# Token-choice stages: gates widened by DMA through memory, down products one unit behind, small loads before the stacks

## The chip, the cores and the metric

The kernel runs on all 8 cores of one Trainium2 chip, each with 1,024 tokens (4 sequences of 256, width 128). The metric is the device time of the slowest core, the median of the runs. Lower is better.

## The reference, cut to what matters

The program is six blocks with residuals. The fourth and the sixth are the mixture below (stages `d` and `f`).

```
h = layernorm(x)
probs = softmax(h @ router_w)                 # 8 experts
gates = probs where in the top 2 of 8, else 0
shared = gelu(h @ shared_up) @ shared_down    # 128 -> 512 -> 128
routed = sum_e gates[:, e] * (gelu(h @ up[e]) @ down[e])
x = x + 0.5 * (shared + routed + h)
```

## The kernel before

Every token passes all nine experts (the shared one first). A unit is one expert on 512 of the 1,024 tokens, so a stage has 18 units. A product in full precision is three TensorE products of rounded parts and remainders (`three`): 12 for up and 12 for down in each unit. ScalarE takes Gelu and rounds; VectorE multiplies hidden values by the gates and forms the remainders. Gates lie with tokens on partitions; TensorE turns them, and for each routed unit one product spreads a gate row over 128 partitions in PSUM. TensorE's order is up(m), spread(m), down(m - 2). In stage `d` the expert weights also come from memory through two raw buffers, and all loads share SyncE's queue.

Of the kernel before, what the change touches and what calls it, by code (L numbers as in the profile page):

```python
# [19 lines left out]
P = 128  # L20
# [85 lines left out]
def keep_warm(pe, T, bank, count, columns=512):  # L106


    for _ in range(count):
        pe.matmul(bank[:, 0:columns], T["sel"][:, 0, 0, 0:P], T["sel"][:, 0, 0, 0:columns], start=True, stop=True)  # L110
# [139 lines left out]

def top2_gates(dve, chain, act_sems, nc, T, n, gate):

    lg, prio = T["logits"], T["prio"]
    red = n.sb("red", [P, 2, TILES])
    left, key, hot = (n.sb(k, [P, TILES, E]) for k in ("left", "key", "hot"))
    softmax_experts(chain, (*act_sems, dve), nc, T, red)
    for place in range(2):
        among = left if place else lg
        chain(dve.tensor_reduce(red[:, 0, :], among[:, :, :], AX.X, ALU.max))
        chain(dve.tensor_tensor(key[:, :, :], among[:, :, :], bcast(red[:, 0, :], E), ALU.is_equal))  # L260

        chain(dve.tensor_tensor(key[:, :, :], key[:, :, :], prio[:, :].unsqueeze(1).to_broadcast([P, TILES, E]), ALU.mult))
        chain(dve.tensor_reduce(red[:, 1, :], key[:, :, :], AX.X, ALU.max))
        chain(dve.tensor_tensor(hot[:, :, :], key[:, :, :], bcast(red[:, 1, :], E), ALU.is_equal))

        chain(dve.scalar_tensor_tensor(left[:, :, :], hot[:, :, :], -2.0, among[:, :, :], ALU.mult, ALU.add))
    chain(dve.tensor_scalar(key[:, :, :], left[:, :, :], 0.0, 0.5, ALU.is_lt, ALU.mult))
    chain(dve.tensor_tensor(gate, key[:, :, :], lg[:, :, :], ALU.mult))

# [155 lines left out]
def load_stack(sp, S, k):  # L425

    if k >= 2:
        sp.wait_ge(S["s_wl"], k - 1)
    raw, done = S["raw"][k % 2], S["s_raw"][k % 2]
    sp.dma_start(raw[:, 0, :], S["weights"][k][0]).then_inc(done, 16)  # L430
    sp.dma_start(raw[:, 1, :].rearrange("p (c d) -> p c d", c=FC), S["weights"][k][1]).then_inc(done, 16)


def token_choice(nc, tag, T, router, S, first_time, pool_late=None, loads=()):

# [6 lines left out]
    with ExitStack() as ctx:  # L442
# [9 lines left out]
        gates = n.sb("gates", [P, TILES, E])  # L452
        gate_parts = n.sb("gate_parts", [P, TILES, 2, E])
        gT = n.sb("gT", [2 * E, UNITS, UW], F32R)
        both = n.sb("both", [2 * E, E], F32R)
        ps_h = n.ps("ps_h", [P, FC, UW])
# [4 lines left out]
        s_lg, s_lgc = n.sem("logits_ready"), n.sem("logits_stored")  # L461
        s_c, s_in, s_out, s_parts, s_both = (n.sem(k) for k in ("chain", "shifted", "exp_done", "gate_parts_ready", "rows_of_expert"))
        s_turn, s_gT, s_spread = n.sem("gates_turned"), n.sem("gates_stored"), n.sem("gates_spread")
        s_up, s_gelu, s_gated, s_hi, s_lo = ([n.sem(f"{k}{half}") for half in range(2)]
                                             for k in ("up_done", "gelu_done", "h_gated", "h_hi", "h_lo"))
        s_down, s_yT, s_back = n.sem("down_done"), n.sem("y_stored"), n.sem("y_turned")
        block = ctx.enter_context(nc.Block())
# [4 lines left out]
        @block.sync  # L472
        def _(sp):
            if first_time:
                for k in range(2, NE):
                    load_stack(sp, S, k)
                    if k == 3:
                        for dst, src, done in loads:
                            sp.dma_start(dst, src).then_inc(done, 16)

        @block.gpsimd
        def _(pool):
            for u in range(UNITS):
                layernorm_rstd(pool, T, tmp, s_var, s_rstd, tiles(u), u)
            pool.tensor_tensor(both[:, :], ident[0:2 * E, 0:E], ident[0:2 * E, E:2 * E], ALU.add).then_inc(s_both, 1)
            if pool_late:
                pool_late(pool)

        @block.tensor
        def _(pe):  # L490
# [28 lines left out]
            def turn_gates():  # L519
                pe.wait_ge(s_parts, 1)  # L520
                for i in range(UNITS):
                    for t in range(UT):
                        ins = pe.transpose(ps_g[0:2 * E, i, t * P:(t + 1) * P],
                                           gate_parts[:, i * UT + t, :, :].rearrange("p k e -> p (k e)"), ident[:, :])
                    ins.then_inc(s_turn, 1)

            def spread_gates(m):
                e, i = divmod(m, UNITS)
                if m >= SHARED + 2:
                    pe.wait_ge(s_gated[1], m - SHARED - 1)  # L530
                else:
                    pe.wait_ge(s_both, 1)
                    pe.wait_ge(s_gT, i + 1)
                pe.matmul(ps_g[:, m % 2, :], both[:, e - 1:e].to_broadcast([2 * E, P]), gT[:, i, :], start=True, stop=True).then_inc(s_spread, 1)  # L534

# [10 lines left out]

            keep_warm(pe, T, ps_h[:, 0, :], 8)
            turn_x(0)
            keep_warm(pe, T, ps_h[:, 0, :], 2)
            turn_x(1)  # L550
            route(0)
            keep_warm(pe, T, ps_h[:, 0, :], 1)
            route(1)
            for m in range(NU + 2):
                if m < NU:
                    up(m)
                if m == SHARED:
                    turn_gates()
                if SHARED <= m < NU:
                    spread_gates(m)  # L560
                if m >= 2:
                    down(m - 2)
            for i in range(UNITS):
# [7 lines left out]
        def _(act):  # L571
# [35 lines left out]
            for m in range(NU + 1):  # L607
                if m >= 1:
                    round_h(m - 1)
                if m < NU:  # L610
                    gelu(m)
                if m == SHARED:
                    for i in range(UNITS):
                        act.wait_ge(s_turn, i + 1)
                        act.activation(gT[:, i, :], ps_g[0:2 * E, i, :], ACT.Copy).then_inc(s_gT, 1)
                if first_time and m % 2 == 0 and m // 2 + 2 < NE:
                    round_weights(m // 2 + 2)
            for i in range(UNITS):
# [4 lines left out]
        def _(dve):  # L623
# [6 lines left out]
            def apply_gate(m):  # L630
                dve.wait_ge(s_spread, m - SHARED + 1)
                for half in range(2):
                    dve.wait_ge(s_gelu[half], m + 1)
                    part = h[m % 2][:, HALVES[half], :]
                    dve.tensor_tensor(part, part, ps_g[:, m % 2, :].unsqueeze(1).to_broadcast([P, FC // 2, UW]), ALU.mult).then_inc(s_gated[half], 1)  # L635

# [23 lines left out]
            dve.wait_ge(s_lgc, UNITS)  # L660
            top2_gates(dve, chain, (s_in, s_out), nc, T, n, gates[:, :, :])
            chain(dve.tensor_copy(gate_parts[:, :, 0, :].bitcast(F32R), gates[:, :, :]))
            dve.tensor_tensor(gate_parts[:, :, 1, :], gates[:, :, :], gate_parts[:, :, 0, :], ALU.subtract).then_inc(s_parts, 1)
            if first_time:
                rest_of_weights(1, slice(1, 2))
            for m in range(NU + 1):
                if m >= 1:
                    rest_of_h(m - 1)
                if SHARED <= m < NU:
                    apply_gate(m)  # L670
                if first_time and m % 2 == 1 and m // 2 + 2 < NE:
                    rest_of_weights(m // 2 + 2, slice(0, 2))
                if m == SHARED + 1:
                    dve.wait_ge(s_xn, UNITS)
                    dve.scalar_tensor_tensor(x[:, :, :], xn[:, :, :], 0.5, x[:, :, :], ALU.mult, ALU.add)
            for i in range(UNITS):
                dve.wait_ge(s_back, i + 1)
                ts = slice(i * UT, (i + 1) * UT)
                dve.tensor_tensor(x[:, ts, :], ps_g[:, i, :].rearrange("p (t d) -> p t d", d=D), x[:, ts, :], ALU.add)  # L679

# [956 lines left out]
def program(nc, A, out):  # L1637

    with ExitStack() as ctx:
# [113 lines left out]

        token_choice(nc, "d", T, router1, S, True, prepare_layer1, [(*pair, s_l1) for pair in layer1_loads])
        with ExitStack() as c:
# [3 lines left out]
            project_and_mlp(nc, "em", T, a_all, mlp)  # L1759
        token_choice(nc, "f", T, router1, S, False)  # L1760

        with nc.Block() as block:
            @block.sync
            def _(sp):
                sp.dma_start(out.rearrange("b (c p) d -> p (b c) d", p=P), T["x"][:, :, :]).then_inc(s_out, 16)
                sp.wait_ge(s_out, 16)

# [28 lines left out]
```

## Time and profile before

| what | value |
|---|---|
| median of 3 runs | 708.67 us (706.92 to 712.04) |
| profiled execution, span of its slowest core | 708.65 us, 706.9 us |
| busy share PE, DVE, ACT, POOL | 81%, 69%, 52%, 19% |
| granted clock, mean of the core | 0.913 of 2.4 GHz |
| gate spread L534 in stage f | x16, 497 ns median |
| Gelu L581, rounding L591 (half a unit) | 1.01, 1.05 us |
| gate L635, remainder L644 (half a unit) | 1.21, 1.22 us |
| remainder of a stack L626 (once per two units, stage d) | 1.22 us |
| first up product of a stage | 299.41 us (d), 582.88 us (f) |
| first down product | 315.16 us (d), 597.61 us (f) |

Times are microseconds from the start of the span. PE is TensorE, DVE VectorE, ACT ScalarE, POOL GpSimd, SP SyncE. Matmuls overlap, so their spacing, not their length, is the pace.

### The profile page before, as it was taken

The page shows a single profiled execution, that of the slowest core. Times are in us where ns is not written, and L with a number is a line of the kernel's source. Part 1 is how long each engine was busy: PE and PEld are TensorE (multiplying, and loading weights), DVE is VectorE, ACT ScalarE, POOL GpSimd, SP SyncE. Part 2 cuts the span into 40 slices and gives each one's busy share as a digit, 9 for nine tenths or more (in the row PEclk, how much of TensorE's full clock was granted, in tenths as well). Part 3 has the DMA queues.
Part 4 walks back from the last instruction along what each step waited for, and adds up shares of the span by engine and source line. Part 5 has one row for each costly group of instructions (what it writes and reads, how often), then busy time and mean ns, then how long its engine had stood idle before and what let it go on. Part 6 is the DMA issues. An engine that isn't in the chain of part 4 may idle for free. (4 is left out here: it accounts for less than half of the span.)

```text
span 706.9 us, 10120 instructions; the slowest of 8 cores (696.0 to 706.9 us)
## 1 busy us (share of the span) xinstructions
PE 575.6 (81%) x3522; PEld 464.8 (66%) x3522; DVE 488.4 (69%) x1148; ACT 367.4 (52%) x562; POOL 137.4 (19%) x135
## 2 busy tenths in 40 slices
PE   2049977999950799789799996899995858999996
PEld 2039965777630798667577775788874746777774
DVE  3884857777638488576887767766756766877774
ACT  2335723776620475374767552566651416666553
POOL 3663636010011065100600005000003410000000
PEclk9998978999975699589999999999997958999999
DMA  6620000110000000152110000110100000000001
GB/s 171 163 75 1 2 0 16 31 32 24 9 0 0 1 1 1 31 95 81 46 55 7 0 1 0 31 32 17 31 2 0 1 0 1 0 1 0 1 1 30
DMA packets 23128, 17.54 MB, mean 25 GB/s; under 512 B 3519, under 2 KB 20435, under 8 KB 23078
## 3 DMA queue, kind: packets, MB, share of 16 engines
q1 hardware_dynamic: 23078, 16.89, 9.6%
q8 instruction: 29, 0.48, 0.3%
q14 instruction: 21, 0.17, 0.1%
HBM read 12.69 MB, written 0.52 MB: 19 GB/s over the span
## 5 line engine op out<-in xcount | busy, mean ns | idle before, releaser
L797 DVE CUSTOM_DVE_ANT_0 ec_sums<-ec_ps_s,k_within 128x256 f32<-128x256 f32 x128 | 48.3, 421 | 21.8 <-PE ec_ps_s L927 21.7
L591 ACT ACTIVATE f_hh<-f_h 128x1024 fp32r<-128x1024 f32 x36 | 36.2, 1055 | 39.0 <-PE f_ps_y L422 39.0
L791 DVE TENSOR_REDUCE b_mx<-b_ps_s 128x2 f32<-128x512 f32 x64 | 43.2, 687 | 19.0 <-PE b_ps_s L927 18.9
L644 DVE TENSOR_TENSOR f_hl<-f_h,f_hh 128x1024 fp32r<-128x1024 f32 x32 | 37.8, 1222 | 24.6 <-ACT f_hh L591 24.6
L644 DVE TENSOR_TENSOR d_hl<-d_h,d_hh 128x1024 fp32r<-128x1024 f32 x32 | 38.9, 1258 | 22.9 <-ACT d_hh L591 22.8
L1088 ACT ACTIVATE ec_pT<-ec_ps_t 128x512 f32<-128x512 f32 x64 | 38.1, 599 | 29.1 <-PE ec_ps_t L949 28.1
L591 ACT ACTIVATE d_hh<-d_h 128x1024 fp32r<-128x1024 f32 x36 | 36.4, 1055 | 30.3 <-PE d_ps_y L422 27.5
L1088 ACT ACTIVATE b_pT<-b_ps_t 128x512 f32<-128x512 f32 x64 | 38.0, 598 | 21.1 <-PE b_ps_t L940 20.4
L940 PE MATMUL b_ps_t<-b_qm,b_kz 128*128 128x256 f32 x128 | 36.0, 317 | 3.3 <-DVE b_qm L805 2.0
L635 DVE TENSOR_TENSOR f_h<-f_h,f_ps_g 128x1024 f32<-128x1024 f32 x32 | 37.5, 1215 | 1.4 <-PE f_ps_g L534 1.4
L635 DVE TENSOR_TENSOR d_h<-d_h,d_ps_g 128x1024 f32<-128x1024 f32 x32 | 37.5, 1214 | 1.5 <-PE d_ps_g L534 1.5
L940 PE MATMUL ec_ps_t<-ec_qm,ec_kz 128*128 128x256 f32 x128 | 35.9, 312 | 1.3 <-DVE ec_qm L805 0.9
L927 PE MATMUL b_ps_s<-b_kz,b_qs 128*128 128x256 f32 x128 | 32.9, 291 | 3.6 <-DMA b_kz<-b_ks 2.6
L420 PE MATMUL d_ps_h<-d_xh,k_stack_hi 128*128 128x512 f32 x72 | 30.5, 423 | 6.4 <-ACT d_h L581 6.4
L581 ACT ACTIVATE d_h<-d_ps_h 128x1024 f32<-128x1024 f32 x36 | 34.7, 1013 | 1.8 <-PE d_ps_h L422 1.8
L581 ACT ACTIVATE f_h<-f_ps_h 128x1024 f32<-128x1024 f32 x36 | 34.7, 1012 | 1.8 <-PE f_ps_h L422 1.8
L927 PE MATMUL ec_ps_s<-ec_kz,ec_qs 128*128 128x256 f32 x128 | 32.4, 286 | 2.6 <-DMA ec_kz<-ec_ks 1.5
L940 PEld LDWEIGHTS b_ps_t<-b_qm,b_kz 128*128 128x128 f32 x128 | 23.1, 188 | 12.9 <-ACT b_pT L1088 6.6
L420 PE MATMUL f_ps_h<-f_xh,k_stack_hi 128*128 128x512 f32 x72 | 29.8, 413 | 1.1 <-ACT f_h L581 1.1
L421 PE MATMUL d_ps_h<-d_xh,k_stack_lo 128*128 128x512 f32 x72 | 30.1, 418 | 0.0
L420 PE MATMUL d_ps_y<-d_hh,k_stack_hi 128*128 128x512 f32 x72 | 30.0, 417 | 0.0
L420 PE MATMUL f_ps_y<-f_hh,k_stack_hi 128*128 128x512 f32 x72 | 30.0, 417 | 0.0
(518 smaller groups left out, 1740.3 us busy)
## 6 DMA issues: line engine op xcount, KB each, us to landing
k_rawstack<-in_L_ffn_w SPq DMA_DIRECT2D x12, 256.0 KB, 4.7
k_rawstack<-in_L_ffn_routed_up SPq DMA_DIRECT2D x8, 256.0 KB, 3.2
k_rawstack<-in_L_ffn_routed_down SPq DMA_DIRECT2D x8, 256.0 KB, 3.8
b_kz<-b_ks SPq DMA_DIRECT2D x28, 64.0 KB, 2.0
ec_kz<-ec_ks SPq DMA_DIRECT2D x28, 64.0 KB, 2.0
k_va<-in_c_sel SPq DMA_DIRECT2D x2, 512.0 KB
w_raw<-in_L_ffn_w SPq DMA_DIRECT2D x4, 256.0 KB, 2.9
k_x<-in_L_attn_x SPq DMA_DIRECT2D x1, 512.0 KB, 3.9
```

The costliest lines, as they stand in the source:

```text
L420: pe.matmul(out, wa[cols], ma, start=first, stop=False)
L421: pe.matmul(out, wb[cols], ma, start=False, stop=False)
L581: act.activation(h[m % 2][:, HALVES[half], :], ps_h[:, HALVES[half], :], ACT.Gelu).then_inc(s_gelu[half], 1)
L591: act.activation(hh[m % 2][:, HALVES[half], :], h[m % 2][:, HALVES[half], :], ACT.Copy, scale=0.5 if m < SHARED else 1.0).then_inc(s_hi[ha ...
L635: dve.tensor_tensor(part, part, ps_g[:, m % 2, :].unsqueeze(1).to_broadcast([P, FC // 2, UW]), ALU.mult).then_inc(s_gated[half], 1)
L644: dve.tensor_tensor(dst, src, rounded.bitcast(F32), ALU.subtract).then_inc(s_lo[half], 1)
L791: ins = dve.tensor_reduce(mx[:, u, :], ps_s[:, head % 2, :, :], AX.X, ALU.max)
L797: ins = dve.tensor_tensor_reduce(sums[:, head % 2, c, :], ps_s[:, head % 2, c, :], dist["within"][:, c, :], 1.0, LOWEST, ALU.add, ALU.max, ...
L927: ins = pe.matmul(ps_s[:, head % 2, c, :], qs[n % 2][:, g, c * P:(c + 1) * P], kz[n % 3][:, g, h, :], start=True, stop=True)
L940: ins = pe.matmul(ps_t[:, head % 2, c, :], kz[n % 3][:, g, h, c * P:(c + 1) * P], qm[n % 2][:, g, :], start=c == 0 or dist is None, stop=d ...
L1088: act.activation(pT[:, head % (QUADS * HG), :, :], ps_t[:, head % 2, :, :], ACT.Exp, scale=SM_SCALE).then_inc(sem["probs"], 1)
```

## The change

The turned gates (8 rows of 1,024) are stored to memory, and each expert's row is read back with one DMA that writes it to all 128 partitions (512 KB), in two buffers in turn; the rounded and remainder parts of the gates and the spread products are gone. Down products run one unit behind the up products instead of two, and the gates are turned one unit earlier. In stage `d` the small loads for the next layer are issued after stack 2 and ahead of stack 3, and stacks are rounded in another place. More warming products run ahead of a stage. The result is stored in two halves from within stage `f`. GpSimd's late work in stage `d` waits for the first gated unit.

```diff
-            gate_parts / both / s_parts / s_both / s_spread
+        gT = n.sb("gT", [E, UNITS, UW])
+        wide = [n.sb("gates_wide", [P, UNITS, UW]), xT]
...
+            def widen_gates(r):
+                if r >= 2:
+                    sp.wait_ge(s_gated[0], UNITS * (r - 1))
+                    sp.wait_ge(s_gated[1], UNITS * (r - 1))
+                sp.dma_start(wide[r % 2][:, :, :].rearrange("p u w -> p (u w)"), gate_rows[r:r + 1, :].to_broadcast([P, UNITS * UW])).then_inc(s_wide[r % 2], 16)
             if first_time:
-                for k in range(2, NE):
-                    load_stack(sp, S, k)
-                    if k == 3:
-                        for dst, src, done in loads:
-                            sp.dma_start(dst, src).then_inc(done, 16)
+                load_stack(sp, S, 2)
+                for dst, src, done in loads:
+                    sp.dma_start(dst, src).then_inc(done, 16)
+                load_stack(sp, S, 3)
+            sp.wait_ge(s_gT, UNITS)
+            sp.dma_start(gate_rows[:, :], gT[:, :, :].rearrange("e u w -> e (u w)")).then_inc(s_rows, 16)
+            sp.wait_ge(s_rows, 16)
+            for r in range(E):
+                if first_time and 2 <= r and r + 2 < NE:
+                    load_stack(sp, S, r + 2)
+                widen_gates(r)
+            if store is not None:
+                for i in range(UNITS):
+                    sp.wait_ge(s_added, i + 1)
+                    sp.dma_start(store[0][:, tiles(i), :], x[:, tiles(i), :]).then_inc(store[1], 16)
+                sp.wait_ge(store[1], 16 * UNITS)
...
             if pool_late:
+                pool.wait_ge(s_gated[1], 1)
                 pool_late(pool)
...
-            keep_warm(pe, T, ps_h[:, 0, :], 8)
+            keep_warm(pe, T, ps_h[:, 0, :], 12)
...
-            keep_warm(pe, T, ps_h[:, 0, :], 1)
+            keep_warm(pe, T, ps_h[:, 0, :], 4)
             route(1)
-            for m in range(NU + 2):
+            for m in range(NU + 1):
                 if m < NU:
                     up(m)
-                if m == SHARED:
+                if m == SHARED - 1:
                     turn_gates()
-                if SHARED <= m < NU:
-                    spread_gates(m)
-                if m >= 2:
-                    down(m - 2)
+                if m >= 1:
+                    down(m - 1)
...
-                if first_time and m % 2 == 0 and m // 2 + 2 < NE:
-                    round_weights(m // 2 + 2)
+                if first_time and m % 2 == 0 and 2 <= m // 2 + 1 < NE:
+                    round_weights(m // 2 + 1)
...
             def apply_gate(m):
-                dve.wait_ge(s_spread, m - SHARED + 1)
+                r, i = divmod(m - SHARED, UNITS)
+                dve.wait_ge(s_wide[r % 2], 16 * (r // 2 + 1))
...
-                    dve.tensor_tensor(part, part, ps_g[:, m % 2, :].unsqueeze(1).to_broadcast([P, FC // 2, UW]), ALU.mult).then_inc(s_gated[half], 1)
+                    dve.tensor_tensor(part, part, wide[r % 2][:, i, :].unsqueeze(1).to_broadcast([P, FC // 2, UW]), ALU.mult).then_inc(s_gated[half], 1)
```

## Rows read from the trace of the kernel before

**Rows 1.** Timeline, stage f: start, us, engine, line, what.

```profile
641.20 0.50 PE L420 MATMUL f_ps_y<-f_hh,k_stack_hi 128*128 128x512 f32 x1
...
643.87 0.39 PE L422 MATMUL f_ps_y<-f_hl,k_stack_hi 128*128 128x512 f32 x1
...
646.68 0.39 PE L422 MATMUL f_ps_h<-f_xl,k_stack_hi 128*128 128x512 f32 x1
...
647.42 0.50 PE L420 MATMUL f_ps_y<-f_hh,k_stack_hi 128*128 128x512 f32 x1
```

**Rows 2.** Timeline: SyncE's queue and ScalarE in stage d, the last store.

```profile
318.45 10.71 SPq L479 DMA_DIRECT2D k_bqk<-in_L_attn_bq  x1
...
337.18 1.06 ACT L574 ACTIVATE k_stack_hi<-k_rawstack 128x1024 fp32r<-128x1024 f32 x1 [8.86 <-DMA k_rawstack<-in_L_ffn_routed_down]
...
702.55 0.40 SPq L1765 DMA_DIRECT2D out<-k_x  x1
```

**Rows 3.** The page's DMA issues: KB each, us to landing.

```profile
k_x<-in_L_attn_x SPq DMA_DIRECT2D x1, 512.0 KB, 3.9
```

More of the change, by code:

```diff
@@ L248, in softmax_experts, with top2_gates @@
     chain(dve.tensor_tensor(lg[:, :, :], lg[:, :, :], bcast(red[:, 1, :], E), ALU.mult))
-def top2_gates(dve, chain, act_sems, nc, T, n, gate):
+def top2_gates(dve, chain, act_sems, nc, T, n, gate, s_gates):
     lg, prio = T["logits"], T["prio"]
@@ L267, in top2_gates @@
     chain(dve.tensor_scalar(key[:, :, :], left[:, :, :], 0.0, 0.5, ALU.is_lt, ALU.mult))
-    chain(dve.tensor_tensor(gate, key[:, :, :], lg[:, :, :], ALU.mult))
+    dve.tensor_tensor(gate, key[:, :, :], lg[:, :, :], ALU.mult).then_inc(s_gates, 1)
 def gates_expert_choice(nc, tag, T, ahead):
@@ L431, in load_stack, with token_choice @@
     sp.dma_start(raw[:, 1, :].rearrange("p (c d) -> p c d", c=FC), S["weights"][k][1]).then_inc(done, 16)
-def token_choice(nc, tag, T, router, S, first_time, pool_late=None, loads=()):
+def token_choice(nc, tag, T, router, S, gate_rows, first_time, pool_late=None, loads=(), store=None):
     x, mean, rstd, ident = T["x"], T["mean"], T["rstd"], T["ident"]
@@ L452, in token_choice @@
         gates = n.sb("gates", [P, TILES, E])
-        gate_parts = n.sb("gate_parts", [P, TILES, 2, E])
-        gT = n.sb("gT", [2 * E, UNITS, UW], F32R)
-        both = n.sb("both", [2 * E, E], F32R)
+        gT = n.sb("gT", [E, UNITS, UW])
+        wide = [n.sb("gates_wide", [P, UNITS, UW]), xT]
         ps_h = n.ps("ps_h", [P, FC, UW])
@@ L461, in token_choice @@
         s_lg, s_lgc = n.sem("logits_ready"), n.sem("logits_stored")
-        s_c, s_in, s_out, s_parts, s_both = (n.sem(k) for k in ("chain", "shifted", "exp_done", "gate_parts_ready", "rows_of_expert"))
-        s_turn, s_gT, s_spread = n.sem("gates_turned"), n.sem("gates_stored"), n.sem("gates_spread")
+        s_c, s_in, s_out, s_gates = (n.sem(k) for k in ("chain", "shifted", "exp_done", "gates_ready"))
+        s_turn, s_gT, s_wide = n.sem("gates_turned"), n.sem("gates_stored"), [n.sem(f"gates_wide{b}") for b in range(2)]
+        s_rows = n.sem("gates_in_memory")
         s_up, s_gelu, s_gated, s_hi, s_lo = ([n.sem(f"{k}{half}") for half in range(2)]
                                              for k in ("up_done", "gelu_done", "h_gated", "h_hi", "h_lo"))
-        s_down, s_yT, s_back = n.sem("down_done"), n.sem("y_stored"), n.sem("y_turned")
+        s_down, s_yT, s_back, s_added = n.sem("down_done"), n.sem("y_stored"), n.sem("y_turned"), n.sem("x_added")
         block = ctx.enter_context(nc.Block())
@@ L484, in _ @@
                 layernorm_rstd(pool, T, tmp, s_var, s_rstd, tiles(u), u)
-            pool.tensor_tensor(both[:, :], ident[0:2 * E, 0:E], ident[0:2 * E, E:2 * E], ALU.add).then_inc(s_both, 1)
             if pool_late:
+                pool.wait_ge(s_gated[1], 1)
                 pool_late(pool)
@@ L519, in turn_gates @@
             def turn_gates():
-                pe.wait_ge(s_parts, 1)
+                pe.wait_ge(s_gates, 1)
                 for i in range(UNITS):
                     for t in range(UT):
-                        ins = pe.transpose(ps_g[0:2 * E, i, t * P:(t + 1) * P],
-                                           gate_parts[:, i * UT + t, :, :].rearrange("p k e -> p (k e)"), ident[:, :])
+                        ins = pe.transpose(ps_g[0:E, i, t * P:(t + 1) * P], gates[:, i * UT + t, :], ident[:, :])
                     ins.then_inc(s_turn, 1)
[L527 to L534, printed above, removed]
             def down(m):
@@ L611, in _ @@
                     gelu(m)
-                if m == SHARED:
+                if m == SHARED - 1:
                     for i in range(UNITS):
                         act.wait_ge(s_turn, i + 1)
-                        act.activation(gT[:, i, :], ps_g[0:2 * E, i, :], ACT.Copy).then_inc(s_gT, 1)
-                if first_time and m % 2 == 0 and m // 2 + 2 < NE:
-                    round_weights(m // 2 + 2)
+                        act.activation(gT[:, i, :], ps_g[0:E, i, :], ACT.Copy).then_inc(s_gT, 1)
+                if first_time and m % 2 == 0 and 2 <= m // 2 + 1 < NE:
+                    round_weights(m // 2 + 1)
             for i in range(UNITS):
@@ L660, in _ @@
             dve.wait_ge(s_lgc, UNITS)
[L661 to L665, printed above, removed]
+            top2_gates(dve, chain, (s_in, s_out), nc, T, n, gates[:, :, :], s_gates)
             for m in range(NU + 1):
@@ L668, in _ @@
                     rest_of_h(m - 1)
+                if first_time and m == 1:
+                    rest_of_weights(1, slice(1, 2))
                 if SHARED <= m < NU:
                     apply_gate(m)
-                if first_time and m % 2 == 1 and m // 2 + 2 < NE:
-                    rest_of_weights(m // 2 + 2, slice(0, 2))
+                if first_time and m % 2 == 0 and 2 <= m // 2 + 1 < NE:
+                    rest_of_weights(m // 2 + 1, slice(0, 2))
                 if m == SHARED + 1:
@@ L678, in _ @@
                 ts = slice(i * UT, (i + 1) * UT)
-                dve.tensor_tensor(x[:, ts, :], ps_g[:, i, :].rearrange("p (t d) -> p t d", d=D), x[:, ts, :], ALU.add)
+                dve.tensor_tensor(x[:, ts, :], ps_g[:, i, :].rearrange("p (t d) -> p t d", d=D), x[:, ts, :], ALU.add).then_inc(s_added, 1)
 def attention(nc, tag, T, W, dist, result, residual, beside=None):
@@ L1752, in prepare_layer1 @@
             distance_rows(pool, Chain(pool, s_w1), neg, bias, attn1, dist, T)
-        token_choice(nc, "d", T, router1, S, True, prepare_layer1, [(*pair, s_l1) for pair in layer1_loads])
+        token_choice(nc, "d", T, router1, S, A["gate_rows"][0], True, prepare_layer1, [(*pair, s_l1) for pair in layer1_loads])
         with ExitStack() as c:
@@ L1759, in program @@
             project_and_mlp(nc, "em", T, a_all, mlp)
[L1760 to L1766, printed above, removed]
+        token_choice(nc, "f", T, router1, S, A["gate_rows"][1], False, store=(out.rearrange("b (c p) d -> p (b c) d", p=P), s_out))
 def kernel(**inputs):
@@ L1791 @@
     out = nc.dram_tensor("out_0", (BATCH, SEQ, D), F32, kind="ExternalOutput").ap()
+    aps["gate_rows"] = nc.dram_tensor("gate_rows", (2, E, TILES * P), F32, kind="Internal").ap()
     program(nc, aps, out)
```

## The prediction

> Where the change acts, the two token-choice stages, TensorE sets the pace. One unit of stage f lasts 647.42 - 641.20 = 6.22 us. The unbroken run of 12 products from 643.87 to 646.68 is 0.234 us each, so the 24 products of a unit need 5.62 us, and the gate spread between up and down costs the other 0.60 us [rows 1]. That spread goes: 16 units x 0.60 = 9.6 us per stage, 19 us in both.
>
> Down products one unit behind start the down chain earlier. They leave about 7 us from the first half of up to its down; Gelu, gate, rounding and remainder of a half are 1.0 + 1.2 + 1.05 + 1.2 us by the table, so no wait in the steady part. VectorE's 4.9 us per unit, 5.5 with its share of the weights in stage d, stays just under 5.62.
>
> In stage d the queue was stuck 10.7 us on a small load, and ScalarE waited 8.9 us for stack 4 [rows 2]; the small loads go earlier, so that wait (about 7 us of TensorE time) goes.
>
> New is the path of the first gates: store, then a widened 512 KB row, some 2 + 4 us [rows 3]. It comes late for the first gated unit: about 2 us in f, about 6 us in d, where it queues behind the small loads and stack 3, with perhaps 1.5 us of low clock behind it. The last down unit waits 0.7 us per stage. The extra warming products cost about as much as an earlier full clock gives. The last store is split and leaves from within the stage: 1 us of the 4.4 from its issue to the end of the span [rows 2].
>
> Sum: 19 + 7 + 1 - 2 - 7.5 - 1.4 = 16 us, and about 3 us from down products that fill waits at the start of both stages: 708.7 - 19 = 690.
>
> The strongest way to end slower: wide rows and stacks share one queue, and if each of the 16 rows lands 1.7 us too late, 27 us of waits make it 717.
>
> I predict 690 us, range 683 to 699; faster by over 1% 0.90, within 1% 0.07, slower by over 1% 0.03.

## The result, and the profile after

The changed kernel takes 688.26 us (median of 4 runs, 687.13 to 688.64), the kernel before 709.61 us beside it; the ratio is 0.9704, interval 0.9673 to 0.9734. It is faster by 21 us. In some executions, of either kernel, the cores of one die show a lower clock and take longer; times and ratios here are of the others alone.

The page of the changed kernel: span, the shares of TensorE and VectorE, and the two rows of the slices that show clock and DMA.

```profile
span 686.9 us, 10095 instructions; the slowest of 8 cores (682.1 to 686.9 us)
...
PE 552.7 (80%) x3504; PEld 457.0 (67%) x3504; DVE 492.5 (72%) x1144; ACT 375.0 (55%) x562; POOL 145.0 (21%) x133
...
PEclk9999997999985589889699999999999788999999
DMA  6521000111000000043232200010100000211001
```

The unit of stage f that answers to [rows 1], from the timeline. Between the last up product and the first down product now lies the ordinary distance of two products, 0.23 us instead of 0.74, and from up to up a unit takes 643.50 - 637.89 = 5.61 us instead of 6.22.

```profile
637.89 0.39 PE L420 MATMUL f_ps_h<-f_xh,k_stack_hi 128*128 128x512 f32 x1
...
640.47 0.39 PE L422 MATMUL f_ps_h<-f_xl,k_stack_hi 128*128 128x512 f32 x1
640.70 0.39 PE L420 MATMUL f_ps_y<-f_hh,k_stack_hi 128*128 128x512 f32 x1
...
643.27 0.39 PE L422 MATMUL f_ps_y<-f_hl,k_stack_hi 128*128 128x512 f32 x1
643.50 0.39 PE L420 MATMUL f_ps_h<-f_xh,k_stack_hi 128*128 128x512 f32 x1
```

Stage d, which answers to [rows 2], from the timeline. SyncE is still held in the issue of a 0.5 KB load, now 13.5 us and earlier. Stack 3 and the store of the gates come behind it; the first widened row lands for VectorE at 326.79, after a wait of 14.13 us, and TensorE stands 12.43 us. When it starts again its products are 0.43 us apart for a while instead of 0.23. The last row is the split store, 4.6 us before the end of the span.

```profile
301.01 13.53 SPq L485 DMA_DIRECT2D k_bqk<-in_L_attn_bq  x1
...
316.46 0.70 SPq L431 DMA_DIRECT2D k_rawstack<-in_L_ffn_routed_down  x1
317.21 1.34 SPq L488 DMA_DIRECT2D gate_rows<-d_gT  x1
322.64 0.32 SPq L480 DMA_DIRECT2D d_gates_wide<-gate_rows  x1
...
326.79 2.36 DVE L645 TENSOR_TENSOR d_h<-d_h,d_gates_wide 128x1024 f32<-128x1024 f32 x2 [14.13 <-DMA d_gates_wide<-gate_rows]
...
331.47 0.79 PE L420 MATMUL d_ps_y<-d_hh,k_stack_hi 128*128 128x512 f32 x1 [12.43 <-DVE d_hl L654]
332.07 0.63 PE L421 MATMUL d_ps_y<-d_hh,k_stack_lo 128*128 128x512 f32 x1
332.49 0.63 PE L422 MATMUL d_ps_y<-d_hl,k_stack_hi 128*128 128x512 f32 x1
...
682.27 1.30 SPq L498 DMA_DIRECT2D out<-k_x  x2
```

The wide rows themselves are quick; this answers to [rows 3], from the page's DMA issues (KB each, us from issue to landing).

```profile
d_gates_wide<-gate_rows SPq DMA_DIRECT2D x4, 512.0 KB, 3.7
...
f_gates_wide<-gate_rows SPq DMA_DIRECT2D x4, 512.0 KB, 3.5
```

Where the time went, in us, from the traces of all kernels. "Head" is from the first layernorm statistics to the first up product of a stage, "body" from there to the start of the last down product, "row wait" VectorE's longest wait for a widened row in stage d. Each is the median of the eight cores.

| kernel | median, ratio to before | d head, body | d row wait | f head, body |
|---|---|---|---|---|
| before | 709.61 | 10.3, 122.7 | | 11.1, 116.3 |
| changed | 688.26, 0.9704 | 9.4, 118.6 | 14.0 | 9.4, 103.7 |
| old warming | 692.79, 0.9752 | 9.7, 118.9 | 13.6 | 11.1, 105.6 |
| spread by TensorE | 694.05, 0.9769 | 9.1, 113.4 | | 9.4, 113.4 |
| down two behind | 686.58, 0.9654 | 9.1, 117.3 | 14.4 | 9.4, 103.6 |
| six loads late | 678.00, 0.9540 | 9.4, 107.7 | 4.1 | 9.2, 103.9 |
| loads behind stack 3 | 704.47, 0.9920 | 9.6, 135.4 | 31.2 | 9.4, 103.7 |
| tables in 80 + 3 rows | 679.15, 0.9550 | 9.1, 106.4 | 4.0 | 9.3, 104.1 |

Stage f is 14.3 us shorter, stage d only 5.0, and the tail from the last down product to the end 1.4 (706.9 - 699.3 before, 686.9 - 680.7 after): 20.7 of the 21.3 us.

### The profile page after: what moved, and what is told of

It is laid out like the page before. It is cut to its first block and busy times, and to the rows that moved or that the text cites. A ratio compares the mean times of both kernels' runs of the same rounds, so it can differ in the third digit from the quotient of the medians.

```text
span 686.9 us, 10095 instructions; the slowest of 8 cores (682.1 to 686.9 us)
## 1 busy us (share of the span) xinstructions
PE 552.7 (80%) x3504; PEld 457.0 (67%) x3504; DVE 492.5 (72%) x1144; ACT 375.0 (55%) x562; POOL 145.0 (21%) x133
## 3 DMA queue, kind: packets, MB, share of 16 engines
q1 hardware_dynamic: 25430, 25.34, 12.7%
## 5 line engine op out<-in xcount | busy, mean ns | idle before, releaser
L590 ACT ACTIVATE f_h<-f_ps_h 128x1024 f32<-128x1024 f32 x36 | 36.6, 1027 | 16.4 <-PE f_ps_h L422 16.3
L590 ACT ACTIVATE d_h<-d_ps_h 128x1024 f32<-128x1024 f32 x36 | 36.5, 1026 | 15.1 <-PE d_ps_h L422 15.1
L600 ACT ACTIVATE f_hh<-f_h 128x1024 fp32r<-128x1024 f32 x36 | 38.0, 1061 | 7.0 <-DVE f_h L645 6.8
L645 DVE TENSOR_TENSOR d_h<-d_h,d_gates_wide 128x1024 f32<-128x1024 f32 x16 | 19.0, 1219 | 15.5 <-DMA d_gates_wide<-gate_rows 14.1
L1410 POOL TENSOR_SCALAR ce_spread<-k_time,ce_tg_sum 65x256 fp32r<-65x256 f32 x16 | 20.8, 1313 | 42.2 <-DVE ce_tg_sum L1462 30.9
L420 PE MATMUL d_ps_h<-d_xh,k_stack_hi 128*128 128x512 f32 x72 | 28.9, 402 | 0.6 <-ACT d_h L590 0.6
L948 PEld LDWEIGHTS ec_ps_t<-ec_qm,ec_kz 128*128 128x128 f32 x128 | 23.4, 189 | 9.0 <-ACT ec_pT L1096 6.6
L421 PE MATMUL d_ps_y<-d_hh,k_stack_lo 128*128 128x512 f32 x72 | 29.3, 407 | 0.0
```

What stands on the lines that cost most here:

```text
L420: pe.matmul(out, wa[cols], ma, start=first, stop=False)
L421: pe.matmul(out, wb[cols], ma, start=False, stop=False)
L590: act.activation(h[m % 2][:, HALVES[half], :], ps_h[:, HALVES[half], :], ACT.Gelu).then_inc(s_gelu[half], 1)
L600: act.activation(hh[m % 2][:, HALVES[half], :], h[m % 2][:, HALVES[half], :], ACT.Copy, scale=0.5 if m < SHARED else 1.0).then_inc(s_hi[ha ...
L948: ins = pe.matmul(ps_t[:, head % 2, c, :], kz[n % 3][:, g, h, c * P:(c + 1) * P], qm[n % 2][:, g, :], start=c == 0 or dist is None, stop=d ...
L1410: ins = eng.tensor_scalar(spread[:, e % RING, b, :], T["time"][:, :], tg_sum[:, 0, k:k + 1], None, ALU.is_equal)
```

## Experiments

All ratios are to the kernel before, run beside each on the same chip.

### The old warming

```diff
-            keep_warm(pe, T, ps_h[:, 0, :], 12)
+            keep_warm(pe, T, ps_h[:, 0, :], 8)
...
-            keep_warm(pe, T, ps_h[:, 0, :], 4)
+            keep_warm(pe, T, ps_h[:, 0, :], 1)
```

> The changed kernel with the old warming: 8 products at the start of a token-choice stage and 1 before the last router product, instead of 12 and 4. Theory (the unbroken warming brings the full clock forward): in the changed kernel the first up product comes 9.6 us after the first statistics of stage f and all ups run at the full clock; before it came after 11.0 us and 12 products ran at the low clock, 0.43 instead of 0.23 us apart. So each stage gets 3.7 us longer, the kernel 6 to 8 us, about 695.5 us. Rival (the warming costs what it gives, as predicted): within 1 us of 688.3.

Measured: 692.79 us, ratio 0.9752 (0.9722 to 0.9782), 0.5% over the changed kernel. Stage f (head and body) is 3.6 us longer in the median of its cores, as expected; stage d is only 0.7 us longer. There the first gate row comes at a time that the queue sets, so a core that starts its ups late has less to wait: the row wait is 8.6 to 11.2 us on the four cores whose head in d is 11.1 us, 16.0 to 16.7 us on the other four (8.4 us). The first up products of stage f on the slowest core, timelines, first with the old warming, then changed: 0.43 us apart with it, 0.24 without.

```profile
578.32 0.77 PE L420 MATMUL f_ps_h<-f_xh,k_stack_hi 128*128 128x512 f32 x1
578.90 0.63 PE L421 MATMUL f_ps_h<-f_xh,k_stack_lo 128*128 128x512 f32 x1
579.32 0.63 PE L422 MATMUL f_ps_h<-f_xl,k_stack_hi 128*128 128x512 f32 x1
```

```profile
576.82 0.48 PE L420 MATMUL f_ps_h<-f_xh,k_stack_hi 128*128 128x512 f32 x1
577.14 0.40 PE L421 MATMUL f_ps_h<-f_xh,k_stack_lo 128*128 128x512 f32 x1
577.38 0.40 PE L422 MATMUL f_ps_h<-f_xl,k_stack_hi 128*128 128x512 f32 x1
```

The theory holds for f; its sum for d was wrong, so the kernel is 3.4 us over the changed one by the ratios, where 6 to 8 were expected.

### The gates spread by TensorE again

```diff
-            widen_gates(r), the store of gate_rows, s_wide, s_rows
+            gate_parts, both, s_parts, s_both, s_spread as before
...
                 if m == SHARED - 1:
                     turn_gates()
+                if SHARED <= m < NU:
+                    spread_gates(m)
                 if m >= 1:
                     down(m - 1)
```

The first two lines name what goes and what comes back; the rest is code, cut.

> The changed kernel with the gates spread by TensorE again (rounded part and remainder, one product per unit between up and down), and no gates through memory; down one unit behind, the new warming and the new order of loads stay. Theory (the spread product takes 0.60 us of a TensorE-bound unit): a unit of stage f takes 6.2 us instead of 5.6, first up to last down of stage f goes from 104 us to 112.5 us. Stage d gets the same 9.9 us but loses the 12.4 us wait for the first gate row and the low clock after it, so d changes by -6 to -3 us; the kernel takes 691 to 694 us. Rival (the gain of stage f comes from down products one unit behind, the spread hides): stage f stays at 104 to 106 us and the kernel gets faster, below 684 us.

Measured: 694.05 us, ratio 0.9769 (0.9741 to 0.9797). The body of stage f is 113.4 us on every core, 9.7 us more than changed, where 16 x 0.60 gives 9.6. The body of stage d is 113.4 too: with no gate row to wait for, d falls from 118.6 although it carries the same 9.6 us more. The kernel is just over the 691 to 694 us that were expected. The timeline of stage f shows the product back in its place, 0.75 us from the last up to the first down product:

```profile
641.75 0.39 PE L422 MATMUL f_ps_h<-f_xl,k_stack_hi 128*128 128x512 f32 x1
642.07 0.50 PE L545 MATMUL f_ps_g<-f_gT,f_both 16*128 16x512 f32 x1
642.50 0.50 PE L420 MATMUL f_ps_y<-f_hh,k_stack_hi 128*128 128x512 f32 x1
```

The rival falls: with down one unit behind, the spread is not hidden.

### Down two units behind

```diff
-            for m in range(NU + 1):
+            for m in range(NU + 2):
...
-                if m >= 1:
-                    down(m - 1)
+                if m >= 2:
+                    down(m - 2)
```

> The changed kernel with down products two units behind again, all else as changed. Theory (TensorE-bound unit, its products take 5.6 us in either order): the pace of a unit stays 5.6 us, stage f from first up to last down stays within 1 us of 104 us, the kernel within 2 us of 688.3. Rival (the shorter distance is what lets the stage run at TensorE's pace): units of 5.9 us or more and the kernel over 693 us.

Measured: 686.58 us, ratio 0.9654 (0.9616 to 0.9692), an interval that overlaps that of the changed kernel. The body of f is 103.6 us against 103.7. The distance of the down products gives nothing net once the gates come by DMA. The timelines show why: one unit behind, TensorE waits 0.71 us before the down products of the last unit; two behind, it does not, but where the first gate row is waited for, two products are 0.90 to 2.34 us apart, by core, and at most 0.52 one behind. Whether two behind is a little better stays open.

### Six of the small loads late

```diff
-                for dst, src, done in loads:
+                for dst, src, done in loads[:14]:
                     sp.dma_start(dst, src).then_inc(done, 16)
...
                 widen_gates(r)
+                if first_time and r == 3:
+                    for dst, src, done in loads[14:]:
+                        sp.dma_start(dst, src).then_inc(done, 16)
```

> The changed kernel with only the last six of the small loads (the two of the bias tables, the two bias columns, the scale, the distance table) moved from ahead of stack 3 to behind the fourth widened gate row of stage d; the other fourteen stay ahead. Theory (the first gate row of stage d is late because SyncE is held 13.5 us behind the transfers of the bias tables): the 14.1 us wait of VectorE falls to about 3 us as in stage f, TensorE's 12.4 us wait to about 1 us and the low clock after it goes: 12 to 14 us faster, about 675 us, unless a later row or stack is now late by up to 8 us. Rival (row store and widening are slow in stage d by themselves, with the stacks in the same queue): the first wait stays over 10 us and the kernel within 3 us of 688.3.

Measured: 678.00 us, ratio 0.9540 (0.9500 to 0.9581), 11.6 us faster than the changed kernel by the ratios, a little under the 12 to 14 expected; the body of d falls by 10.9 us. The row wait of VectorE in d is 4.1 us in the median instead of 14.0, so the rival, a path of the gates that is slow in stage d by itself, falls. The gate store is issued at 309.53 instead of 317.21. A wait of 2.42 us of TensorE is left, where about 1 was expected, and behind it the low clock comes back for a while (0.43 us from product to product), from the timeline:

```profile
309.53 0.41 SPq L488 DMA_DIRECT2D gate_rows<-d_gT  x1
...
321.48 0.50 PE L420 MATMUL d_ps_y<-d_hh,k_stack_hi 128*128 128x512 f32 x1 [2.42 <-DVE d_hl L657]
...
322.40 0.63 PE L420 MATMUL d_ps_y<-d_hh,k_stack_hi 128*128 128x512 f32 x1
322.83 0.63 PE L421 MATMUL d_ps_y<-d_hh,k_stack_lo 128*128 128x512 f32 x1
```

### The small loads behind stack 3 again

```diff
                 load_stack(sp, S, 2)
+                load_stack(sp, S, 3)
                 for dst, src, done in loads:
                     sp.dma_start(dst, src).then_inc(done, 16)
-                load_stack(sp, S, 3)
```

> The changed kernel with the small loads of stage d behind stack 3 again, as before; gates by DMA, warming and down one unit behind stay. Theory (SyncE's queue is held by the bias tables, and the gate store stands behind them): the small loads are issued from about 309 us instead of 291, the gate store from about 332 instead of 317, so the first gated unit waits about 28 us instead of 14.1 and the kernel takes 13 to 16 us longer, about 702.5 us (ratio to the kernel before about 0.99). Rival (the order of the small loads hardly matters once the stacks have their two buffers): within 3 us of 688.3.

Measured: 704.47 us (704.23 to 706.01), ratio 0.9920 (0.9889 to 0.9951), 15.3 us over the changed kernel by the ratios. The row wait in d is 31.2 us in the median, where about 28 were expected. The hold of SyncE moves with the loads, and the gate store with it, from the timeline:

```profile
322.73 10.72 SPq L486 DMA_DIRECT2D k_bqk<-in_L_attn_bq  x1
...
334.91 0.85 SPq L488 DMA_DIRECT2D gate_rows<-d_gT  x1
```

So gates by DMA needed the new order: without it stage d gets 12.7 us longer than before instead of 4.1 us shorter (bodies).

### The two bias tables in 80 + 3 rows

```diff
-            (bias["aug"][:, :, :], A["c_aug"].rearrange("k (s t) -> k s t", s=2)), (bias["rows"][:, :], A["c_rows"]),
+            *((bias["aug"][rows, :, :], A["c_aug"][rows, :].rearrange("k (s t) -> k s t", s=2)) for rows in (slice(0, 80), slice(80, AUG))),
+            *((bias["rows"][rows, :], A["c_rows"][rows, :]) for rows in (slice(0, 80), slice(80, AUG))),
```

> The changed kernel with the loads of the two bias tables of 83 rows (332 KB and 83 KB) each cut into one of 80 rows and one of 3; order and all else as changed. In the changed kernel the DMA busy share is 0.06, one engine of 16, and 23 to 31 GB/s, from 304 to 314 us while SyncE is held. The Trainium skill (DMA: Bandwidth & Descriptors, Why a DMA increments its semaphore by 16 and not by 1) says that the number of engines is the largest up to 16 that divides the outermost size, 1 for the prime 83. Theory (the tables go through one DMA engine, and that holds the queue in which the gates stand): 80 rows spread over the engines, SyncE is not held, stack 3 and the gate store are issued at about 309 us instead of 316 and 317, the first gated unit waits 4 us as with the late tables, the kernel takes 675 to 679 us, ratio to the kernel before about 0.953. Rival (their bytes or their number hold the queue, however they are cut): the hold of over 10 us stays and the kernel stays within 3 us of 688.3.

Measured: 679.15 us, ratio 0.9550 (0.9501 to 0.9599), at the edge of what was expected. The same bytes in the same order, and the hold is gone: SyncE passes the column load in 0.74 us and stores the gates at 309.30. The timeline, and one stretch of the windows (us of each engine, then clock, DMA share and GB/s):

```profile
303.23 0.74 SPq L485 DMA_DIRECT2D k_bqk<-in_L_attn_bq  x1
...
309.30 0.53 SPq L488 DMA_DIRECT2D gate_rows<-d_gT  x1
```

```profile
304.00:308.00 4.00, 4.00 (x23) 3.12 (x22) 3.79 (x10) 4.00 (x5) 0.00 (x0) 1.00 0.79 179
```

The same windows of the changed kernel, where the tables are one load each:

```profile
304.00:308.00 4.00, 4.00 (x22) 3.16 (x23) 3.79 (x10) 4.00 (x5) 0.00 (x0) 1.00 0.06 27
308.00:312.00 4.00, 4.00 (x19) 3.22 (x18) 2.33 (x4) 3.21 (x5) 0.00 (x0) 1.00 0.08 31
```

0.06 of the DMA engines is one of sixteen. The rival, that the bytes or the number of loads hold the queue, falls.

## Why the prediction was right, and which steps of it missed

The prediction was 690 us with a range of 683 to 699, and 688.26 us was measured. The main mechanism is shown. That the total came so close is partly luck: its terms add up to 8.4 us gained in stage f, 9.9 in stage d and 1 at the end, and 14.3, 5.0 and 1.4 were measured. Three terms missed: warming, the first gate row in f, and above all the first gate row in d.

**Main cause: the spread product left a loop that TensorE bounds. Right.** For each of the 16 gated units of a stage, a TensorE product had spread a gate row over the partitions between the up and the down products. The prediction took 0.60 us per gated unit for it, 9.6 us per stage. With the spread back on TensorE and no gates through memory, all else as changed, stage f got 9.7 us longer (body 113.4 against 103.7 us) and units went back from 5.61 to 6.2 us. In stage f the spread is 9.6 of the 14.3 us gained; it is 19 us in both stages against 21 us in all. The other 4.7 us of stage f are warming, 3.6, and the order of the down products and of the gates, 1.1.

**VectorE stays under TensorE's pace of 5.62 us. Right.** In the steady part of stage f a unit takes 5.61 us, which is TensorE's products alone. In stage d too, behind the first gated unit and the low clock after it, TensorE waits only before the last unit.

**Down one unit behind. Right that it costs nothing in the steady part; what it gives is small.** The prediction gave it about 1.5 us at the start of each stage and took off 0.7 us for a wait at the last unit, 0.8 us net. That wait came: TensorE stood 0.71 us before the down products of the last unit, in both stages and on every core. On cores of the kernel before that had the full clock early, the body of f took 114.5 us; with the spread kept and down one behind, 113.4: 1.1 us net. The gates were turned a unit earlier in it, and no run takes that back alone. With down two behind and the gates by DMA the body is 103.6 against 103.7 us, so there the distance gives nothing.

**Warming costs what it gives. Wrong, by 3.6 us in stage f.** The 7 extra products were booked at zero. With the old counts back, stage f is 3.6 us longer in the median of its cores. Of the eight cores of the kernel before, five came into stage f at the low clock (head 11.1 us, body 116.3 to 116.4) and three at the full clock (8.4 and 114.5). Changed, all eight have a head of 9.4 to 9.6 and a body of 103.5 to 103.9. The lucky cores pay about 1 us, the others gain 3.6, and the slowest core counts. The trace of one core alone hid this.

**The wait for stack 4 in stage d goes. Right.** The prediction said about 7 us for this wait, which ScalarE had for the weights of an expert. With the spread on TensorE, the body of d equals that of f, 113.4 us, so nothing of that wait is left, while before d was longer than f by 6.3 us in the medians.

**The first gate row is about 6 us late in d, and 1.5 us of low clock follow. Right mechanism, half the size.** VectorE waited 14.1 us for it and TensorE 12.4. Cutting two loads of 83 rows into 80 + 3 took 12.5 us off stage d (128.0 to 115.5 us, head and body, medians summed) and gave 679.15 us for the kernel; moving those two and four more loads away gave 678.00. Against stage d with the spread on TensorE (122.5 us) less the 9.6 us of the spread, the gate path in d cost 128.0 - 112.9 = 15.1 us, where 7.5 were booked. The prediction read the 10.7 us in which SyncE was held before as the price of the small loads and let it end with them; it did not ask what held it. The tables moved at 27 GB/s with 0.06 of the DMA engines busy: one engine of sixteen. The same share stands in the trace of the kernel before while SyncE was held, in these windows (us of each engine, then clock, DMA share and GB/s):

```profile
320.00:325.00 5.00, 5.00 (x22) 3.60 (x21) 5.00 (x5) 2.61 (x4) 0.00 (x0) 1.00 0.06 26
325.00:330.00 5.00, 5.00 (x21) 3.65 (x20) 5.00 (x6) 3.32 (x4) 0.00 (x0) 1.00 0.07 26
```

Stack 4 was issued there at 330.62 us, right behind the hold, so its late landing had this cause too by the order of the issues; no run cuts the tables in the kernel before. In the changed kernel the hold took 13.5 us in its new place, the gate store stood behind it, and it took another 5.4 us from the issue of the store to that of the first wide row.

**First gate row in f about 2 us late, and 2 us lost by it. The wait came, the loss did not.** VectorE waited 2.7 us, but TensorE had other products to run: at that place two products are at most 0.52 us apart on any core, against 0.23 elsewhere, and the one wait for a remainder of hidden values that shows on the slowest core is the 0.7 us of the last unit. The waits of stage f on the slowest core (us in total, times, longest):

```profile
DVE f_h L645 <- DMA f_gates_wide<-gate_rows: 2.7, 1, 2.7
PE f_ps_y L420 <- DVE f_hl L654: 0.7, 1, 0.7
```

**The split store, 1 us. Right.** The tail is 1.4 us shorter.

The sum of stage d: the stack wait and the start of the stage -10.5 (133.0 to 122.5 us, the kernel before against the one with the spread on TensorE), the spread -9.6, the gate path +15.1, together -5.0 us. The last term is what is left over, not a measurement of its own; the cut of the tables shows 12.5 us of it. The way to a slower kernel that the prediction named, every wide row 1.7 us late, did not come: wide rows land 3.5 to 3.8 us after their issue, and after the first gated unit neither stage has a wait for them. But it is near in another form: with the small loads behind stack 3 the first row alone was 31 us late and all but about 6 us of the gain was gone (704.47 us). GpSimd's later start and the other place where stacks are rounded were not taken back in any run.

## What to carry to other kernels

In a loop that TensorE bounds, a small product between two chains costs its gap at both sides too, here 0.60 us where the spacing of products is 0.23; replicating a row by DMA cost TensorE almost nothing where no other loads stood ahead of it in the queue (stage f), and 15 us where they did (stage d). When a queue's issuing engine is held for microseconds on a tiny load, look at what went before it and at the DMA share: here a share of 0.06 was one engine, and cutting the 83-row loads into 80 and 3 rows ended the hold. Judge a stage's clock on all cores, since the slowest sets the time.

## What the runs showed of the hardware that was not expected

**A load of 83 rows runs on one DMA engine.** 415 KB of tables kept the share at 0.06 to 0.08 and 26 to 31 GB/s for over 10 us; in 80 + 3 rows the share was 0.79 from 304 to 308 us. The Trainium skill (DMA: Bandwidth & Descriptors, Why a DMA increments its semaphore by 16 and not by 1) says that a DMA uses the largest number of engines up to 16 that divides the outermost size on both of its sides, 1 for 127 partitions; the traces agree, for 83.

**The same code meets two clocks on different cores.** Both pairs of rows are windows of the kernel before from 572 to 582 us (us of each engine, then granted clock): first core 0, whose clock rose to 2.4 GHz near the end of its 8 first warming products, then core 7, which stayed at 1.2 GHz through warming, router and the first 11 up products.

```profile
572.00:577.00 5.00, 3.41 (x8) 2.44 (x8) 3.80 (x24) 0.20 (x1) 1.44 (x2) 0.62 0.00 2
577.00:582.00 5.00, 4.23 (x30) 3.68 (x31) 3.38 (x11) 2.46 (x6) 0.74 (x2) 1.00 0.00 0
```

```profile
572.00:577.00 5.00, 3.97 (x10) 2.67 (x11) 4.65 (x28) 0.00 (x0) 2.17 (x3) 0.50 0.01 2
577.00:582.00 5.00, 5.00 (x23) 4.61 (x22) 2.08 (x5) 2.37 (x5) 0.00 (x0) 0.50 0.00 0
```

Both had run 8 warming products and then stood about a microsecond (1.4 us on core 0, 1.0 on core 7). With 12 products and no such gap, every core of the changed kernel has the full clock by the first up product of stage f; no run separates the count from the gap. The Trainium skill (TensorE: Matmul & The Clock Gate, What's actually happening) names these two levels and calls the moment of the rise run-variable; here it differs even between cores of one execution.

**A short stand can bring the low clock back.** With six of the small loads of stage d issued behind the fourth gate row, TensorE stood 2.42 us before the first gated down products, and its products then went from 0.23 to 0.43 us apart within a microsecond. The length of the stand does not decide it: on the eight cores of that kernel the same stand took 1.9 to 3.3 us, and the low clock followed on five of them, once after 1.93 us, and not on the other three, once not after 2.95 us.
